# Edge stage of a graph-attention layer: softmax weights read from PSUM, local numbers brought by one wide DMA, score groups expanded at other steps

### Which function is being tuned?

```
xn = layernorm(x)
e  = leaky_relu(el[src] + er[dst], 0.2)            # 8 heads
a  = exp(e - segment_max(e, dst)[dst]);  a = a / segment_sum(a, dst)[dst]
gnn = segment_sum(feat_v[src] * a, dst)            # 8 heads x 64
x  = x + gnn + linear_attention(xn)
x  = x + moe_ffn(layernorm(x))                     # 8 experts, top 2
```

### What was edited?

`weights` computes Exp twice, once into a PSUM bank (`row_weights`, the bank that `local_all` had) and once in place as before; `step` takes the weights from PSUM. `chunk_in` brings the 2048 local numbers of a chunk to all 128 partitions by one DMA with a broadcast source, `locals_in` and its products are gone, and `turned_hot` is one comparison of 2048 bf16 numbers in SBUF, at DVE's i=3 behind `rescaled`, which waits for the DMA. PE expands the four score groups of chunk c+2 at i = 5, 8, 11 and 12. Nothing else is touched.

```diff
-DUMMY, ACC, PREP, LOCAL = 0, 2, 4, 5
-BETWEEN = (7, 11, 14)
+DUMMY, ACC, PREP, SHARE = 0, 2, 4, 5
+EXPANDED_AT = (5, 8, 11, 12)
...
-        locals_ = at(o, U * P, dt=BF16)[0:1, :].rearrange("p (b n) -> p b n", b=2); o += U * P
+        locals_ = at(o, U * P, dt=BF16).rearrange("p (b n) -> p b n", b=2); o += U * P
...
-        local_all = ps[:, LOCAL * D:(LOCAL + 2) * D]
+        row_weights = bank[SHARE][:, 0:U * H]
...
             def chunk_in(c, b):
-                act.dma_start(locals_[:, b, :], local_table[bass.ds(c * U, U), :].rearrange("s e -> (s e)").unsqueeze(0))\
+                act.dma_start(locals_[:, b, :], local_table[bass.ds(c * U, U), :].rearrange("s e -> (s e)").unsqueeze(0).broadcast_to([P, U * P]))\
                     .then_inc(s(f"chunk_in{b}"), 16)
...
             def weights(c, v):
                 act.wait_ge(s("e_sub"), c + 1)
+                act.activation(row_weights.rearrange("p (s i h) -> p s i h", s=U, i=2), score_cols(v), ACT.Exp)
                 act.activation(score_cols(v), score_cols(v), ACT.Exp).then_inc(s("p_exp"), 1)
...
-            def turned_hot(c, h):
-                if h == 0:
-                    wait_past(dve, s("er_mm"), c, 1)
-                dve.wait_ge(s("lc_mm"), 2 * c + (h + 1))
-                dve.tensor_scalar(hot_t[:, h * 2 * D:(h + 1) * 2 * D], local_all, p_no[:], None, ALU.is_equal).then_inc(s("hot_t"), 1)
+            def turned_hot(c, b, r):
+                wait_past(dve, s("er_mm"), c, 1)
+                dve.wait_ge(s(f"chunk_in{b}"), 32 * (r + 1))
+                dve.tensor_scalar(hot_t, locals_[:, b, :], p_no[:], None, ALU.is_equal).then_inc(s("hot_t"), 1)
...
-                weighed(row_, row_, row_[:, :, D // 2:]).then_inc(s("step_pv"), 1)
+                weighed(row_, row_, row_weights[:, i * H:(i + 1) * H].rearrange("p (i h) -> p i h", i=2)).then_inc(s("step_pv"), 1)
...
+                    elif i == 3 and ahead:
+                        turned_hot(c + 2, k % 2, lap_round(n, k + 2, 2))
...
                     elif i == 6:
                         outer_ends(c + 1)
-                        if ahead:
-                            turned_hot(c + 2, 0)
...
                     elif i == 10:
                         moved(c + 1)
-                        if ahead:
-                            turned_hot(c + 2, 1)
...
             def expanded(c, b, g):
...
-                if g % 2 == 0:
-                    pe.wait_ge(s("hot_t"), 2 * c + (1 + g // 2))
+                if g == 0:
+                    pe.wait_ge(s("hot_t"), c + 1)
...
-            def locals_in(c, b, r, h):
-                if h == 0:
-                    pe.wait_ge(s(f"chunk_in{b}"), 32 * (r + 1))
-                if later(c, 1) or h:
-                    pe.wait_ge(s("hot_t"), 2 * c + h)
-                for i in range(2):
-                    cols = slice((2 * h + i) * D, (2 * h + i + 1) * D)
-                    last = product(local_all[:, i * D:(i + 1) * D], [(ones_b[0:1, :], locals_[:, b, cols])])
-                last.then_inc(s("lc_mm"), 1)
...
-                if ahead:
-                    locals_in(c + 2, k % 2, lap_round(n, k + 2, 2), 0)
...
-                    elif i == 5 and ahead:
-                        locals_in(c + 2, k % 2, lap_round(n, k + 2, 2), 1)
...
-                    elif i in BETWEEN and ahead:
-                        expanded(c + 2, k % 2, BETWEEN.index(i))
+                    elif i in EXPANDED_AT and ahead:
+                        expanded(c + 2, k % 2, EXPANDED_AT.index(i))
                 if more:
                     empty(False, True).then_inc(s("acc_shut"), 1)
-                if ahead:
-                    expanded(c + 2, k % 2, U // V - 1)
```

More of the change, by code:

```diff
@@ L64 @@
     "fl_mm", "fold_mm", "fold_out", "fold_v", "g_in", "g_mm", "g_out", "g_zero", "hot_t", "jn_den", "jn_m",
-    "jn_x", "lc_mm", "lg_mm", "lg_tp", "lg_xt", "lk_done", "lk_mm", "local_out", "m_in", "m_tp", "mx_b", "mx_mm",
+    "jn_x", "lg_mm", "lg_tp", "lg_xt", "lk_done", "lk_mm", "local_out", "m_in", "m_tp", "mx_b", "mx_mm",
     "mx_n1", "mx_n2", "mx_norm", "mx_out", "mx_q0", "mx_q1", "mx_q2", "mx_q3", "mx_qn", "mx_st0", "mx_st1",
@@ L1327, in _ @@
             dve.memset(halves(ps[:, DUMMY * D:(DUMMY + 2) * D], D)[:, :, 0:HALF], 0.0).then_inc(s("dummy_set"), 1)
-            turned_hot(0, 0)
-            turned_hot(0, 1)
+            turned_hot(0, 0, 0)
             summed_parts(0)
@@ L1344, in _ @@
             shifted(0, 0)
-            turned_hot(1, 0)
-            turned_hot(1, 1)
+            turned_hot(1, 1, 0)
             chunks(dve, chunk)
@@ L1745, in _ @@
             pe.wait_ge(s("er_split"), 5)
-            for h in range(2):
-                locals_in(0, 0, 0, h)
             for g in range(U // V):
@@ L1753, in _ @@
             turned_max(0)
-            for h in range(2):
-                locals_in(1, 1, 0, h)
             for g in range(U // V):
```

### What did one profiled run look like?

How to read it: one execution, slowest core, us unless ns; L and a number is a source line. 1 busy time by engine, 2 the same in 40 slices (tenths; PEclk the granted TensorE clock), 3 DMA queues, 4 the chain that set the end, 5 groups by cost and what they waited for, 6 DMA issues and landing times. The chain is left out here.

```text
span 3053.2 us, 50531 instructions
## 1 busy us (share of the span) xinstructions
PE 2366.0 (77%) x11453; PEld 1756.1 (58%) x11454; DVE 1850.6 (61%) x3950; ACT 1032.1 (34%) x2749; POOL 1392.3 (46%) x1406
## 2 busy tenths in 40 slices
PE   4899999766588888888888888888845528999910
PEld 3677777422266666565655565555635527888810
DVE  5444444468777777677776667667657534444445
ACT  0111111100254444444444444444456513333300
POOL 0000000240088888767776666566127652222266
PEclk9999999889799999889988888898955558999965
DMA  3122222475266666666565656565189944444489
GB/s 131 47 69 69 69 69 69 122 249 171 95 168 172 172 185 174 186 173 173 169 173 157 182 164 175 164 173 169 52 318 197 193 88 131 145 144 144 141 308 382
DMA packets 231082, 483.19 MB, mean 158 GB/s; under 512 B 49540, under 2 KB 75652, under 8 KB 230824
## 3 DMA queue, kind: packets, MB, share of 16 engines
q0 software_dynamic: 85936, 274.85, 31.4%
q1 hardware_dynamic: 134752, 196.94, 21.4%
q10 hardware_dynamic: 10136, 8.39, 0.9%
HBM read 367.68 MB, written 112.37 MB: 157 GB/s over the span
## 5 line engine op out<-in xcount | busy, mean ns | idle before, releaser
L673 POOL DMA_INDIRECT arena<-v_table,idx x832 | 966.7, 1162 | 569.1 <-PE ps L1692 349.4
L1692 PE MATMUL ps<-arena 128*128 128x260 f32 x3328 | 921.5, 424 | 0.0
L1692 PEld LDWEIGHTS ps<-arena 128*128 128x128 f32 x3328 | 663.6, 210 | 136.3 <-issue 26.5
L812 ACT ACTIVATE arena<-ps x832 | 502.8, 604 | 352.5 <-issue 188.5
L1263 DVE TENSOR_TENSOR arena<-arena 128x512 f32<-128x512 f32 x832 | 558.1, 672 | 0.0
L1503 PE MATMUL ps<-arena 128*128 128x24 bf16 (+4 forms) x1994 | 397.6, 329 | 91.0 <-DMA arena<-q_table 76.7
L1503 PEld LDWEIGHTS ps<-arena 128*128 128x128 f32 (+1 forms) x1994 | 261.4, 190 | 227.9 <-issue 101.9
L1508 PE MATMUL ps<-ident,arena 128*128 128x128 f32 x1128 | 213.8, 308 | 181.8 <-DVE arena L1377 127.2
L1508 PEld LDWEIGHTS ps<-ident,arena 128*128 128x128 f32 x1128 | 151.4, 160 | 201.4 <-DVE arena L1377 131.7
L649 POOL TENSOR_SCALAR ag<-ag 128x1 f32<-128x1 f32 x49 | 10.8, 221 | 487.5 <-DVE ag L1048 487.5
L803 ACT ACTIVATE arena<-arena 128x24 bf16 x832 | 179.4, 216 | 150.2 <-issue 113.8
(11 more groups left out here) (265 smaller groups left out, 3594.3 us busy)
## 6 DMA issues: line engine op xcount, KB each, us to landing
y_table<-arena SPq DMA_DIRECT2D x105, 256.0 KB, 2.4
arena<-in_x SPq DMA_DIRECT2D x98, 256.0 KB, 2.8
arena<-v_table,idx POOLq DMA_INDIRECT x832
v_table<-arena SPq DMA_DIRECT2D x49, 260.0 KB, 3.0
agg<-arena SPq DMA_DIRECT2D x49, 260.0 KB
arena<-agg SPq DMA_DIRECT2D x49, 260.0 KB, 10.9
x_mix<-arena SPq DMA_DIRECT2D x49, 256.0 KB, 2.7
arena<-x_mix SPq DMA_DIRECT2D x49, 256.0 KB, 10.9
```

The costliest lines, as they stand in the source:

```text
L673: pool.indirect_dma_start(vg[:, v * U + i, :], None, v_table, bass.IndirectOffsetOnAxis(ap=idx[:, j, i:i + 1], axis=0))\
L812: act.activation(halves(fin[:, bass.ds(room, DH)], HALF), halves(ps[:, bass.ds(room, 2 * D)], D)[:, :, 0:HALF], ACT.Copy).then_inc(s("act_ ...
L1692: return pe.matmul(sums[h], hot[:, i // V, i % V, :], vg[:, b * U + i, h * HALF:(h + 1) * HALF], start=False, stop=False)
```

### What were the times without the change?

| | |
|---|---|
| median of 3 runs | 3050.47 us (3049.75 to 3058.26) |
| the profiled execution | 3055.08 us, its span 3053.2 us |
| busy share of the span | PE 77%, PEld 58%, DVE 61%, ACT 34%, POOL 46% |
| granted PE clock, mean | 0.858 of full speed |
| edge stage, by its first and last reduce | 811.6 us to 2169.9 us |

### Did it help?

Faster: a run takes 7.8% less time than it did.

The changed kernel takes 2807.36 us (median of 5 runs, 2804.51 to 2835.07), the kernel before 3050.91 us beside it: a ratio of 0.922, interval 0.917 to 0.926, 243 us less. The forecast was 2853, with 2805 to 2895 as its own range. The profiled execution is the slowest of the five, 2835.07 us with a span of 2833.1; against the 3055.08 of the profiled execution before it gained 220 us, where the sum had said 197.

The account below looks back on a forecast made before the run. PE and DVE waiting for each other bound the edge stage; 20.0 + 2.4 (closings) + 0.3 = 22.7 us per period instead of 26.84 gave 2858 profiled, 2853 median, own range 2805 to 2895, 8-in-10 range 2795 to 2945.

Parts of the forecast that it names:

- the sum: Edge stage: 20.0 + 2.4 + 0.3 = 22.7 us per period instead of 26.84; 197 us less for the profiled execution.
- The bound: Edge stage: no engine is full; PE and DVE waiting for each other in turn set the 26.84 us period.
- the signs named: Profile after: L1180 idle under 100 us, no `leaked` wait, clock 0.93 or more, indirect DMA near 1.0 us, no wide-DMA wait.
- PE's new loop: PE from reload through empty products and DVE's rescale back to reload: 19.1 to 20.6 us, taken as 20.0.
- the slow phase: PE's clock of 0.50 for 3.41 us after idling, costing 1.5 us; expected to go in most chunks, not all.
- DVE: DVE beside PE's loop: new comparison 1.2 us; by the skill's 693 ns 0.5 us earlier, which PE's loop does not use.
- The weights in PSUM: DVE's products with weights read from PSUM: no visible cost, 0.68 us against 672 ns from SBUF.
- POOL: POOL's indirect DMAs, freed from DVE's two-SBUF-source products: 24.1 us per chunk falls to about 21.2.
- ACT: ACT's own loop 19.1 us with the second Exp, close but not the bound; 0.3 us per chunk added.
- the rival of a low clock and a late ACT: Edge stage: clock stays low, ACT late at closings; 24.2 us per period, 2921 us in all; chance 0.18.
- Closings and the rest: Chunk ends in the edge stage: 2.4 us per period for closings, plus 0.3 for ACT and the wide DMA.
- The slower rival: Wide DMA lands late, deciding from 12.5 us on; at 15 us, 2.4 us more per period, 3166 us; chance 0.06.

Follow-up runs that it names:

- The places alone: Kernel before with only the four score groups moved, to behind steps 5, 8, 11 and 12: 2935.97 us, ratio 0.954.
- the old places: Changed kernel with score groups expanded behind steps 7, 11, 14 and the chunk end: 3014.42 us, ratio 0.979; with weights from SBUF too, 3015.98 us, 0.978.
- the SBUF run: Changed kernel with the rows weighed from SBUF again, no Exp into PSUM: 2957.17 us, ratio 0.960.
- The third Exp: Changed kernel with one more Exp of the same kind into unused PSUM columns: 2840.36 us, ratio 0.920, against 0.919 for the changed kernel.

### Why the prediction held, point by point

*The bound.* PE and DVE waiting for each other in turn: right. The places alone take 4.6% off, and with the old places DVE's 231 to 240 us in front of the reduce stay whatever else is changed. Of the signs named, one did not come out: DVE does stand in front of its comparison, 15.7 us in the 49 periods. PE's wait for `leaked` went from 49 places to two (4.8 us).

*PE's new loop.* The ends were 19.1 and 20.6 us, I took 20.0; it is 18.92, a little under the lower end. The terms other than the clock are right within some tenths: from the end of the empty products (891.56) to the reload (892.49) are 0.93 us where I had 0.87, and four steps take 3.67 where I had 3.9. What I mis-sized is the clock. I kept part of the slow phase in the quiet chunks; with PE's 2.3 us idle gap gone the granted clock there is 1.00 without exception in the quiet chunk shown, and 0.94 in the mean of the stage, against 0.88.

*DVE.* The comparison takes 0.79 us in the mean, not 1.2. The forecast held that PE's loop has no use for the difference; no run tests that. Of the Trainium skill's 693 ns ("VectorE: DVE Perf Modes", "The perf-mode tier table") the trace shows the unhindered form at 0.74 us, nearer than my estimate from a form that reads fp32.

*The weights in PSUM.* 667 ns: free on DVE, as said.

*POOL.* I predicted 21.2 us per chunk; 16 x (0.993 + 0.30) + 0.5 = 21.2. The reading of single lines of the timeline carried this, and the SBUF run confirmed it from the other side. That POOL "can lose some ground" was near its limit: once, at 1010.36 us, DVE had waited 3.88 us for rows that had not landed.

*ACT.* I gave it 0.3 us per chunk for the second Exp and the landing. The third Exp shows no clear cost; the landing has it, 15.7 us in all or 0.3 per chunk. ACT's own loop, which I put at 19.1 us with the second Exp, is shorter: the quiet chunk takes 18.92 us and ACT still waits 0.58 and 1.16 in it, which leaves 17.2. PE's wait for ACT in the closings did not grow either, 47.4 us against 50.0. With the clock at 0.94 and ACT in time, the rival of a low clock and a late ACT falls.

*Closings and the rest.* 22.23 - 18.92 = 3.3 us per period where I had 2.4 + 0.3. There are still 43 closings ((269 - 98) / 4), with 47.4 us of waiting for ACT. Of the 0.6 us more, 0.5 are as much as what I had not seen, PE's jump back in the loop: 22.7 us over the 49 periods. In the kernel before, PE waited in front of the same transpose 49 times in the 49 periods, always put down to DVE. Each of these waits is 2.3 to 2.4 us long but for two of the six at a jump, 3.25 and 2.58 us: the jump lay under the wait for DVE and hardly reached past it.

*The sum.* 22.23 instead of 22.7 makes 23 us over 49 periods, the distance of the profiled executions (2835 against 2858). It is that near by luck: the quiet chunk was 1.1 us too long in the forecast, the closings and the rest 0.6 too short. That the median lies another 28 us below its profiled execution, where it had been 5, is chance of the runs: 2804 to 2835 for one kernel. The profiled one has the lowest mean granted clock of the five, 0.874 against 0.879 to 0.884; what lies behind that is not in the profile of one of them, and stays open. So the distance from forecast to median, 46 us, is half an error of the sum and half the choice of the execution. The range does not follow from its two ends either: 20.6 + 2.7 and 19.3 + 2.7 are 0.6 and 0.7 us from 22.7, or 29 and 34 us over 49 periods, and give 2819 to 2882. The stated 2805 to 2895 is wider by 13 or 14 us on each side, and the median lies in that margin.

*The slower rival.* Its mechanism is real and its price was right in kind: 2 us per chunk for a doubled DMA, with a landing of 5.0 to 7.0 us where I had put 5 to 6. It needed some 12 to make the kernel slower, and so did not decide.

### What carries over to other kernels?

Where two engines each wait a few us for the other once per round, the last small piece of one that releases the other is what to move; look at what stands behind it in the queue, not at its duration. Then ask which engine is next: here POOL would have taken half of the gain with its 24 to 25 us per chunk, and the cure (one operand of DVE's products in PSUM) was worth nothing before the move and 4% behind it. An engine's idle time hides what happens in it; when it goes, loop jumps and landings come into the path, and are then worth an edit of their own.

### What was not expected of the hardware?

The comparison, one SBUF source, bf16 to bf16, delays POOL's indirect DMA as the two-source operations do. In the changed kernel:

```profile
891.94 1.27 POOL L673 DMA_INDIRECT arena<-v_table,idx  x1 [0.30 <-issue]
...
970.30 0.75 DVE L1176 TENSOR_SCALAR arena<-arena,p_no 128x2048 bf16<-128x2048 bf16 x1 [0.54 <-DMA arena<-pen_table]
970.41 1.47 POOL L673 DMA_INDIRECT arena<-v_table,idx  x1 [0.30 <-issue]
```

The first lasts until 893.21, 0.12 us behind the end of the comparison at 892.35 + 0.74 = 893.09; the one of 970.41 us lasted 1.47 us, to 971.88, 0.83 us behind the end of a comparison (970.30 + 0.75) that had begun before it, the distance seen behind the products of the earlier trace rows. These are no single cases: in the edge stage 15 indirect DMAs end 0.12 to 0.13 us behind the end of a comparison that began after them, and 26 end 0.80 to 0.83 us behind one that was running when they began; undisturbed ones take 0.95 us. The rule of the Trainium skill, "SBUF — State Buffer", "Who interferes with whom", that two-port modes of DVE lock GpSimd out agrees with it. It costs little here, some 0.2 us of POOL per chunk, since the comparison is short and comes once per chunk.

A jump back of a long loop body costs PE 2.5 to 4.9 us here when nothing else covers it, and a body two or four times as long is not slower to run. The four waits that went with a body of 12 chunks are the evidence; what the sequencer does in them is not in the trace.
